# Row gathers issued on a schedule of TensorE's groups and slots, and expert outputs weighed later

**Profiler page.** How to read it: one execution, slowest core, us unless ns; L and a number is a source line. 1 busy time by engine, 2 the same in 40 slices (tenths; PEclk the granted TensorE clock), 3 DMA queues, 4 the chain that set the end, 5 groups by cost and what they waited for, 6 DMA issues and landing times.

```text
span 1907.9 us, 32838 instructions
## 1 busy us (share of the span) xinstructions
PE 1699.1 (89%) x9092; PEld 733.0 (38%) x9092; DVE 1509.0 (79%) x4269; ACT 1480.4 (78%) x2737; POOL 1088.9 (57%) x1009
## 2 busy tenths in 40 slices
PE   6889999898898989988888989899999879698998
PEld 5722222222222222222222222222222879597887
DVE  5876799888888888888888888888888658367777
ACT  4679999898888888888988888888898557453342
POOL 2203466666766666676666666666666530417552
PEclk9999999999999999999999999999999889799999
DMA  4502111111111111111111111111131444333332
GB/s 142 194 29 92 38 40 47 53 59 39 56 41 57 41 56 43 55 44 52 58 41 55 40 58 41 56 42 46 36 116 36 136 135 151 106 111 110 109 111 75
DMA packets 78326, 135.85 MB, mean 71 GB/s; under 512 B 22336, under 2 KB 43712, under 8 KB 78272
## 3 DMA queue, kind: packets, MB, share of 16 engines
q0 software_dynamic: 31744, 69.27, 12.1%
q1 hardware_dynamic: 46528, 65.92, 10.2%
HBM read 91.04 MB, written 39.85 MB: 69 GB/s over the span
## 4 chain that ended last, share of the span: by engine, by line
PE 61%; ACT 18%; issue 7%; DVE 4%; another core or an unknown queue 3%; POOL 1%; DMA 0%; ACTq 0%; DVEq 0%; POOLq 0%
PE ps L817 36%; PE ps L857 15%; ACT arena L1023 11%; PE ps L828 9%; ACT arena L1036 6%; DVE arena L1339 1%; PE ps L874 1%; DVE hTs_low L1584 0%; ACT arena L1040 0%; POOL arena L719 0%; DVE arena L1409 0%; DMA arena<-slot_inputs 0%; DVE arena L1399 0%; DVE arena L1599 0%
## 5 line engine op out<-in xcount | busy, mean ns | idle before, releaser
L664 POOL DMA_INDIRECT arena<-kv_rows,gidx x800 | 852.1, 1065 | 492.8 <-issue 217.3
L817 PE MATMUL ps<-arena,w2t 128*64 128x512 f32 x4096 | 999.5, 619 | 129.7 <-ACT arena L1023 53.7
L1339 DVE TENSOR_SCALAR arena<-arena 128x256 f32<-128x256 f32 x2400 | 747.1, 367 | 152.5 <-remote 89.9
L1023 ACT ACTIVATE arena<-arena 128x256 f32<-128x256 f32 x1696 | 733.6, 511 | 1.9 <-DVE arena L1329 1.9
L1036 ACT ACTIVATE arena<-ps,b 128x1024 f32<-128x1024 f32 x512 | 569.7, 1113 | 155.9 <-remote 118.3
L817 PEld LDWEIGHTS ps<-arena,w2t 128*64 128x64 f32 x4096 | 280.5, 139 | 833.6 <-issue 649.3
L828 PE MATMUL ps<-arena,w3win 128*32 128x512 f32 x2048 | 274.6, 608 | 7.4 <-ACT arena L1036 4.6
L645 POOL DMA_INDIRECT slot_inputs<-xstage,istage x64 | 87.6, 1369 | 107.5 <-issue 68.0
L719 POOL DMA_INDIRECT arena<-slot_outputs,slot_get x64 | 71.9, 1124 | 101.6 <-DMA slot_outputs<-arena 61.1
L828 PEld LDWEIGHTS ps<-arena,w3win 128*32 128x32 f32 x2048 | 40.5, 108 | 221.5 <-issue 191.2
L1409 DVE TENSOR_TENSOR arena<-arena 128x1152 f32<-128x1152 f32 (+4 forms) x160 | 101.7, 636 | 0.3
(11 more groups left out here) (150 smaller groups left out, 1945.5 us busy)
## 6 DMA issues: line engine op xcount, KB each, us to landing
arena<-kv_rows,gidx POOLq DMA_INDIRECT x800
slot_inputs<-arena SPq DMA_DIRECT2D x16, 640.0 KB, 3.7
arena<-slot_inputs SPq DMA_DIRECT2D x40, 256.0 KB
slot_outputs<-arena SPq DMA_DIRECT2D x40, 256.0 KB
arena<-in_L_attn_x_dram SPq DMA_DIRECT2D x16, 256.0 KB, 2.8
xstage<-arena SPq DMA_DIRECT2D x16, 256.0 KB
xn_rows<-arena SPq DMA_DIRECT2D x16, 256.0 KB
arena<-in_L_attn_x_dram SPq DMA_DIRECT2D x8, 512.0 KB
```

The source lines that it names most:

```text
L664: pool.indirect_dma_start(out=kvg[:, h, r, :], out_offset=None, in_=kv_dram, in_offset=bass.IndirectOffsetOnAxis(ap=gidx[:, h, r:r + 1], a ...
L817: last = nc.tensor.matmul(ps_l2(s)[v * G2:(v + 1) * G2, u, :], w2t[:, :], r1[:, s % R1, 4 * u + 2 * v:4 * u + 2 * v + 2, :], start=True, s ...
L1023: last = nc.scalar.activation(r1[:, s % R1, k, :], hneg_now, ACT.Relu, bias=hb_now[:, at:at + 1])
L1339: row = nc.vector.tensor_scalar(r1[:, s % R1, k, :], hneg_now, hb_now[:, at:at + 1], 0.0, ALU.add, ALU.max)
```

**Starting point.**

| | us |
|---|---|
| median of 3 runs | 1908.3 (1904.3 to 1913.9) |
| profiled execution, its own time | 1909.68 |
| its span | 1907.9 |
| TensorE matmuls busy | 1699.1 (89%) |
| VectorE busy | 1509.0 (79%) |
| ScalarE busy | 1480.4 (78%) |
| GpSimd busy | 1088.9 (57%) |

**Reference program.**

```python
# attention: each token attends to the 25 best of its batch, chosen by a pairwise network
pair = relu(h[:, :, None, :] - h[:, None, :, :] + b1)
pair = relu(einsum('bijf,gf->bijg', pair, W2) + b2)
sim  = einsum('bijg,og->bijo', pair, W3)[..., 0] + b3
_, top_idx = top_k(sim, 25)                  # diagonal set to 0 first
q, k, v = split(qkv)                         # 32 heads of 2
attn = softmax(scores + mask(top_idx))       # then attn @ v, Wout, bout, plus its input

# experts: 8 experts, 2 per token, 1280 slots each
buf[e, pos] = x[token]                       # scatter of tokens to slots
gate, up = split(einsum('ecd,edm->ecm', buf, w_up_gate))       # 176 + 176
out_buf = einsum('eci,eid->ecd', silu(gate) * up, w_down)
y[token] += w * out_buf[e, pos]              # two weighed outputs for each token

# shared part: the same form for every token, 704 wide
shared = (silu(gate_s) * up_s) @ shared_w_down
out = x + attention(xn) + y + shared
```

**Change tried.** The gathers of tiles 29 to 31 wait for counts of finished expert groups (`gu_done`), two for each group or two for every three gathers, and the last seven of tile 31 for slots of the shared part (`sgu_done`). Before, the wait stood before every third gather from the paced ones on, with an earlier group number. The 8 output gathers of each chunk wait for slots too, and count in two semaphores, one for each half of the chunk. The residual is added before a chunk's output gathers instead of after. VectorE weighs a chunk's first two tiles at slot 7 (chunk 0) or at the chunk's last slot, the other two in the second slot of the next chunk. The attention steps of tiles 30 and 31 stand at other slots.

```diff
-        ys_gathered = [sem(f"ys_gathered{i}") for i in range(2)]
+        ys_gathered = [[sem(f"ys_gathered{i}{half}") for half in ("front", "back")] for i in range(2)]
...
-        EXP_SLOT = {1: NT - 2, 5: NT - 1}
+        EXP_SLOT = {5: NT - 2, 31: NT - 1}
...
+            held = {}
+
+            def hold(what, count):
+
+                if count > held.get(what.name, 0):
+                    held[what.name] = count
+                    wait_alone(pool, "pool", what, count)
+
+            def gather_turn(t, r, paced):
+
+                if t == NT - 1 and r >= IN_GROUPS:
+                    return sgu_done, 1 + (r - IN_GROUPS) // 2
+                return gu_done, GATHER_GROUP[t] + ((r - paced) // 2 if t == NT - 3 else r * 2 // 3)
+
             def gather_tile(b, h, first, paced):
...
-                    if paced < r and (r - paced) % 3 == 0:
-
-                        wait_alone(pool, "pool", gu_done, GATHER_GROUP[b * HALVES + h] + (r - paced) // 3)
+                    if r >= paced and t in GATHER_GROUP:
+                        hold(*gather_turn(t, r, paced))
                     pool.indirect_dma_start(
...
-            GATHER_GROUP = {NT - 3: 0, NT - 2: 4, NT - 1: 15}
+            GATHER_GROUP = {NT - 3: 0, NT - 2: 8, NT - 1: 27}
+            IN_GROUPS = 18
...
+            def output_turn(c, i):
+
+                if c == 0:
+                    return (4, 5, 5, 5, 6, 6, 6, 7)[i]
+                return c * SM + 2 + i // 2 if c == 1 else c * SM - 1 + i * 3 // 4
+
             def gather_outputs(c):
...
                 for n in range(CT):
                     for k in range(2):
+                        hold(sgu_done, output_turn(c, 2 * n + k))
                         pool.indirect_dma_start(
                             out=ys[c % 2][:, n, k, :], out_offset=None, in_=yslot_dram,
-                            in_offset=bass.IndirectOffsetOnAxis(ap=slot_get[:, c * CT + n, k:k + 1], axis=0)).then_inc(ys_gathered[c % 2], 16)
+                            in_offset=bass.IndirectOffsetOnAxis(ap=slot_get[:, c * CT + n, k:k + 1], axis=0))\
+                            .then_inc(ys_gathered[c % 2][n // 2], 16)
...
             for c in range(NCH):
+                add_residual(c)
                 gather_outputs(c)
-                add_residual(c)
...
-                if m == 4 and c in EXP_SLOT:
-                    exp_scores(EXP_SLOT[c])
+                if q in EXP_SLOT:
+                    exp_scores(EXP_SLOT[q])
...
-            ATTENTION_SLOT = {q: (t, i) for t, slots in ((NT - 2, (1, 2, 7, 8, 13, 14, 19, 20)), (NT - 1, (25, 26, 31, 32, 37, 38, 43, 44)))
+            ATTENTION_SLOT = {q: (t, i) for t, slots in ((NT - 2, (0, 1, 2, 4, 10, 12, 16, 18)), (NT - 1, (22, 24, 28, 30, 34, 36, 40, 42)))
                               for i, q in enumerate(slots)}
+
+            WEIGH_SLOT = {SM + 1: (0, (0, 1)), SM + 2: (0, (2, 3))}
+            for c in range(1, NCH):
+                WEIGH_SLOT[c * SM + JC] = (c, (0, 1))
+                WEIGH_SLOT[c * SM + SM + 1] = (c, (2, 3))
...
                 if n == 0:
-                    dve.wait_ge(ys_gathered[c % 2], (c // 2 + 1) * (16 * 2 * CT))
                     dve.wait_ge(resid_ready, 2 * c + 2)
+                if n % 2 == 0:
+                    dve.wait_ge(ys_gathered[c % 2][n // 2], (c // 2 + 1) * (16 * CT))
...
-                if c and m == 0:
-                    for n in (2, 3):
-                        weigh_output(c - 1, n)
+                if q in WEIGH_SLOT:
+                    for n in WEIGH_SLOT[q][1]:
+                        weigh_output(WEIGH_SLOT[q][0], n)
...
-                if m == 4:
-                    weigh_output(c, 0)
-                if m == JC:
-                    weigh_output(c, 1)
```

**Effect.** Faster: a run takes 2.3% less time than it did.

| | before | after |
|---|---|---|
| median, us | 1909.95 (4 runs) | 1864.61 (4 runs) |
| lowest and highest, us | 1904.32, 1913.9 | 1859.36, 1866.23 |
| span of the profiled execution, us | 1907.9 | 1862.3 |
| mean granted clock of TensorE | 0.962 | 0.975 |

The ratio is 0.9771, with a 95% interval of 0.9744 to 0.9798: faster by about 45 us.

What follows compares the result with a forecast made beforehand. The prediction took TensorE to set the pace in the two stages touched, losing time to back-to-back gathers and a wait for outputs: 1908.3 - (38.3 + 5.9 = 44.2) = 1864 us, range 1850 to 1888.

Steps and rivals of the forecast that it cites:

- TensorE's two hollows go: 1530-1560 and 1620-1650 us: 136 and 187 missing matmuls, 16.1 and 22.2 us, together 38.3 us, come back.
- Spread gathers cost almost nothing: Gathers issued one or two per group of about 4 us were expected to cost TensorE almost nothing.
- The forecast's rival: Each gather holds TensorE back wherever issued, 38.3 us stay, late outputs stall seven later chunks: 1950 us; slower had chance 0.05.
- A run of gathers holds back TensorE's instructions: In the two short stretches, a long run of gathers delays delivery of TensorE's unrolled instructions; "issue" waits 26.8 us.
- The first wait for expert outputs goes: Start of shared part: VectorE waited 9.6 us for first output gathers and bias, then TensorE 5.9 us; 5.9 us saved.
- The sum: Both losses together, 38.3 + 5.9 = 44.2 us, taken off 1908.3 us: 1864 us.

**Why the prediction was right about the time, short in one of its terms and wrong in the other.**

**The main cause.** The gain of 45 us is the gathers of the last three tiles no longer being issued back to back in the expert part. With only their waits of before put back, everything else as changed, the kernel stood at 1.0016 times the kernel before; with only the new gather schedule put into the kernel before, at 0.9747. The expert part took 210.1 and 163.1 us in those two; it took 208.4 in the kernel before and 161.1 in the changed one.

**TensorE's two hollows go (forecast 38.3 us): right mechanism, too small.** Hollows are the stretches in which TensorE ran far fewer matmuls than it could, beside a run of gathers. The expert part gained 47.4 us. The forecast counted missing matmuls in two windows of 30 us. The two fives of groups that hold the large hollows gave 16.7 and 23.4 us, 1.8 more than it counted; the second hollow ran past its window's end, to 1651 us. A third, beside the gathers of tile 29 in groups 0 to 4, was not counted at all and gave 4.7 us. Groups 30 to 34 gave 2.2 us with no gather beside them: in the kernel before, the granted clock stayed at the lower of its two levels (1.2 of 2.4 GHz) for five microseconds after the second hollow. The forecast named this as possible and put no figure on it. Windows of the kernel before, behind that hollow:

```profile
1651.00:1656.00 5.00, 4.95 (x24) 4.95 (x24) 3.84 (x8) 4.70 (x9) 0.00 (x0) 0.50 0.24 64
1656.00:1661.00 5.00, 5.00 (x43) 5.00 (x43) 3.57 (x10) 4.02 (x11) 0.00 (x0) 0.98 0.67 218
```

The first five microseconds hold 24 matmuls at a granted clock of 0.50, the next five 43 at 0.98; 19 matmuls at 43 per 5 us are 2.2 us.

**Spread gathers cost almost nothing: right.** Beside one or two gathers each, five groups take 20.0 to 20.5 us, and groups 15 to 19 took 20.1 in the kernel before with no gather beside them. (Groups 20 to 24 take 22.2 us in both kernels.) The forecast's rival, that each gather costs TensorE its share wherever it stands, would have left the 38 us; it does not hold, and neither does a fixed price for one that follows another at once: in runs of eight the expert part took 168.5 us, not the 203 of such a price.

**A run of gathers holds back TensorE's instructions: right as far as the runs go.** Weight loads and matmuls of one accumulation, for which the profile shows nothing waited for, started once, twice or three times 0.70 us after one another. It is not the bytes: with a quarter of the rows in the same run the expert part was still 209.6 us. It is not the number of packets by itself: plain copies of all the rows, with as many packets at two and a half times the rate, left it at 169.6, though in runs of 13 us only. And nothing but a gap is needed: pairs of gathers that wait for each other's landing and not for TensorE gave 160.2. By which path GpSimd's issuing of gathers slows TensorE's instructions stays open; no instruction packet moved on the DMA queues during most of the second hollow, and the one as it began took 1.0 us like the others, so a refill stuck behind gathers in a queue is not shown.

**The first wait for expert outputs goes (forecast 5.9 us): wrong.** The wait that was meant went: VectorE no longer waits 9.6 us for the first outputs and the bias addition. But TensorE's loss moved, and the shared part as a whole gained 0.9 us (215.7 to 214.8). The forecast took the new place of the weighing to be free. The changed kernel weighs chunk 0 in slots 7 and 8, right ahead of the addition that TensorE's next chunk waits for, while GpSimd adds the next residual. The timeline of GpSimd and VectorE in the changed kernel:

```profile
1680.71 2.40 POOL L750 TENSOR_TENSOR arena<-arena 128x1024 f32<-128x1024 f32 x1
1683.20 2.74 POOL L752 TENSOR_TENSOR arena<-arena,bout 128x1024 f32<-128x1024 f32 x1
...
1680.16 3.52 DVE L1611 TENSOR_TENSOR hTs_low<-xstage,hTs_high 128x512 fp32r<-128x512 f32 x1
1683.60 4.06 DVE L1627 SCALAR_TENSOR_TENSOR arena<-arena,route_w 128x256 f32<-128x256 f32 x4
1687.58 0.68 DVE L1605 TENSOR_TENSOR xstage<-xstage,ps 128x512 f32<-128x512 f32 x1
1688.18 0.68 DVE L1611 TENSOR_TENSOR hTs_low<-off_diag,hTs_high 128x512 fp32r<-128x512 f32 x1
1688.78 1.91 DVE L1627 SCALAR_TENSOR_TENSOR arena<-arena,route_w 128x256 f32<-128x256 f32 x4
```

The instruction at L1611 takes 0.68 us without GpSimd's addition beside it and 3.52 us with it, and the four weighings beside GpSimd's second addition take 4.06 us where the next four took 1.91. TensorE then waited 5.0 us, as much as these two delays together (2.84 and 2.15). No run moved the addition, so this rests on the trace, which repeats it: seven more of these instructions are stretched to between 2.07 and 2.88 us in the changed kernel's shared part, and each of the eight ends 0.55 or 0.56 us after the addition that it met. The Trainium skill, "SBUF — State Buffer", section "SBUF: two separate sides", says that VectorE and GpSimd share one pair of ports, an exclusive lock for a whole instruction, which an operation of VectorE with two inputs in SBUF needs against one of GpSimd that reads there; L1611 has two such inputs, and 3.52 us beside 0.68 agrees; L1605, with one input in PSUM, takes 0.67 to 0.69 us beside the same additions. The section also gives the ports to whichever starts first, and there the records do not agree: the instruction that took 3.52 us is recorded as starting 0.55 us before GpSimd's, and it waited.

Chunk 1 became 3.4 us shorter (34.2 to 30.8), but the stretch from the last chunk's first product to the end grew by 1.9 (33.8 to 35.7), and the chunks between moved by 1.5 us or less. With the new gather schedule alone these two took 34.2 and 33.8 us, as in the kernel before, so both shifts come with the later weighing and the new order around it.

**The sum** came out at the measured time in part by luck, because three errors cancelled: 9.1 us too little for the hollows, 5.0 too much for the shared part, and a first part that took 2.7 us longer in the profiled run, which the change doesn't touch.

**What to carry to other kernels.**

Where an engine idles on "issue", with its data ready and its instructions evenly late, look at what GpSimd is issuing at that time: here indirect gathers back to back for more than about ten microseconds went with TensorE's instructions starting late (208.4 us for the expert part), and the same gathers in ones and twos with gaps of about two microseconds or more cost next to nothing (161.1 and 160.2). A wait placed in a queue only spaces its work if it is still unmet when reached; waits on groups that were done before the row numbers came made tile 31's gathers a single run of 32 us. A wait that is removed by moving work later is worth its length only if the new place is free: check what the neighbours on the shared engines do there.

**What was not expected of the hardware.**

The hollow does not depend on the amount fetched: 32 rows or 128 for each gather, 209.6 and 210.1 us. TensorE's instructions start in it on steps of 0.70 us, often one at a step. The two large ones of the kernel before begin nine and thirteen microseconds after their run of gathers begins, and end three to four after it ends; with a quarter of the rows they began after six to seven. TensorE's granted clock followed the idling down, to 0.65 over the worst 30 us before and 0.56 in the window shown with a quarter of the rows, stayed at 0.50 for five microseconds after the second hollow, and stood at 1.00 in the same stretch once the gathers were spread.
